# Loading x 4 to 7 ahead of wg, another order of the gate and next q groups, and WO behind its block in the first and last super tile

## The edit

Chunks 4 and 5 have their statistics ahead of the issue of wg, and wg's load follows them. SyncE's store of XR 0 goes behind the loads of x 8 to 11, which now wait for wg. TensorE transposes x 4 and 5 and runs the first half of super tile 1's q groups ahead of all gate groups; gate groups 2 and 3 come after the second half. The banks of the first 20 groups follow a list of their own, ScalarE and VectorE follow the new order, and the first scores wait for three gates where they waited for two and for the v copies. In phase two, WO follows its projection in the first super tile; the last two blocks' WO both follow the last projection, and VectorE scales block 30 after the last count.

```diff
@@ -180,10 +180,12 @@
 
     KINDS = "qkvg"
     NE = 20
-    GORDER = ([(0, kind, i) for kind in KINDS for i in range(4)]
-              + [(1, "q", i) for i in range(4)]
+    GORDER = ([(0, kind, i) for kind in "qkv" for i in range(4)]
+              + [(0, "g", 0), (0, "g", 1)] + [(1, "q", i) for i in range(4)]
+              + [(0, "g", 2), (0, "g", 3)]
               + [(1, kind, i) for i in range(4) for kind in "kvg"]
               + [(s, kind, i) for s in range(2, NS) for i in range(4) for kind in KINDS])
+    GBANK0 = (0, 1, 2, 4, 5, 6, 7, 0, 1, 2, 4, 5, 6, 4, 0, 1, 2, 7, 5, 6)
     GNUM = {key: n for n, key in enumerate(GORDER)}
     PORDER = [key for key in GORDER if key[1] in "qk"]
     PNUM = {key: n for n, key in enumerate(PORDER)}
@@ -194,7 +196,7 @@
 
     def gbank(g):
 
-        return (0, 1, 2, 4, 5, 6, 7)[g % 7] if g < NE else (g - NE) % 3
+        return GBANK0[g] if g < NE else (g - NE) % 3
 
     def gprev(g):
 
@@ -401,26 +403,27 @@
             bank_free(gnum(0, "v", i))
             vgroup(0, i)
 
-        for i in range(4):
-            if i % 2 == 0:
-                e.wait_ge(d_wt["wg"][i // 2], 16)
+        xt(4)
+        e.wait_ge(v_xr, 5)
+        xt(5)
+        e.wait_ge(v_xr, 6)
+        for j in range(4):
+            bank_free(gnum(1, "q", j))
+            qkg(1, "q", j, 0, 2 * CH)
+        e.wait_ge(d_wt["wg"][0], 16)
+        for i in range(2):
             bank_free(gnum(0, "g", i))
             qkg(0, "g", i)
-            if i == 0:
-                xt(4)
-            elif i == 1:
-                e.wait_ge(v_xr, 5)
-                xt(5)
-                e.wait_ge(v_xr, 6)
-                for j in range(4):
-                    bank_free(gnum(1, "q", j))
-                    qkg(1, "q", j, 0, 2 * CH)
         xt(6)
         e.wait_ge(v_xr, 7)
         xt(7)
         e.wait_ge(v_xr, 8)
         for j in range(4):
             qkg(1, "q", j, 2 * CH, SW)
+        e.wait_ge(d_wt["wg"][1], 16)
+        for i in range(2, 4):
+            bank_free(gnum(0, "g", i))
+            qkg(0, "g", i)
 
 
         for s in range(1, NS + 1):
@@ -453,10 +456,11 @@
                 if ca:
                     e.wait_ge(v_at, ca)
                 else:
-                    e.wait_ge(a_v, 4)
+                    e.wait_ge(a_th, 3)
+                scores(ca)
+                if ca == 0:
+                    e.wait_ge(a_th, 4)
                     e.wait_ge(v_qf, 8)
-                    e.wait_ge(a_th, 2)
-                scores(ca)
                 e.wait_ge(g_qg, ca + 1)
                 e.wait_ge(v_sb, 2 * ca + 1)
                 carried(ca)
@@ -486,18 +490,25 @@
             for f in range(32 * s, 32 * s + 32):
                 if s:
                     fcs(f)
-            for n in range(8 * s, 8 * s + 8):
-                if n == 0:
-
-                    wom(0)
-                    wom(1)
-                    pjs(0, 0, 28)
-                    pjs(1, 0, 28)
-                    pjs(0, 28)
-                    pjs(1, 28)
-                elif n > 1:
+            if s == 0:
+
+                wom(0)
+                wom(1)
+                pjs(0, 0, 28)
+                pjs(1, 0, 28)
+                pjs(0, 28)
+                pjs(1, 28)
+                for n in range(2, 8):
+                    pjs(n)
+                    wom(n)
+            else:
+                for n in range(8 * s, min(8 * s + 8, NB - 2)):
                     wom(n)
                     pjs(n)
+        for n in (NB - 2, NB - 1):
+            pjs(n)
+        for n in (NB - 2, NB - 1):
+            wom(n)
 
     def act_program(e):
         def xnorm0(c):
@@ -590,26 +601,24 @@
             e.activation(GQF[:, ft * P:(ft + 1) * P], r1t, AF.Exp, scale=NLGF[:, ft:ft + 1]
                          ).then_inc(a_tb, 1)
         vcopy(0, 1)
+        xnorm0(4)
         vcopy(0, 2)
         for h in range(H):
             o = ((h % 2) * 4 + h // 2) * P
             e.activation(DMASK[:, o:o + P], tsc, AF.Exp, scale=NLGB[:, h:h + 1]
                          ).then_inc(a_tb, 1)
         vcopy(0, 3)
-        xnorm0(4)
+        for c in range(5, 8):
+            xnorm0(c)
         gate(0, 0)
-        xnorm0(5)
         gate(0, 1)
-        xnorm0(6)
-        gate(0, 2)
-        xnorm0(7)
-        gate(0, 3)
+        if NCH > 8:
+            lnsum(8)
+            lnsq(8)
         for i in range(4):
             phi(1, "q", i)
-            if i == 0 and NCH > 8:
-                lnsum(8)
-            if i == 2 and NCH > 8:
-                lnsq(8)
+        gate(0, 2)
+        gate(0, 3)
         for s in range(1, NS):
             for i in range(4):
                 cn = 4 * (s + 1) + i + 1
@@ -784,14 +793,14 @@
                 phi(0, kind, i)
         bn(4)
         bn(5)
+        bn(6)
         xrcopy(4)
         xrcopy(5)
+        bn(7)
         e.wait_ge(a_tb, 21)
         e.tensor_tensor(out=tiles(DMASK, H), in0=tiles(DMASK, H),
                         in1=zmask.unsqueeze(1).to_broadcast([P, H, P]), op=ALU.mult
                         ).then_inc(v_su, 1)
-        bn(6)
-        bn(7)
         xrcopy(6)
         xrcopy(7)
         for i in range(4):
@@ -841,9 +850,11 @@
                 for k in range(5):
                     count(n, k)
                 gg(n)
-                ot(n)
+                if n < NB - 2:
+                    ot(n)
         for k in range(5):
             count(NB - 1, k)
+        ot(NB - 2)
         gg(NB - 1)
         ot(NB - 1)
         e.wait_ge(d_xo[(NB - 1) % 3], 16 * ((NB - 1) // 3 + 1))
@@ -910,17 +921,20 @@
         for i in range(2):
             wload(wq, wq_d, i * D, (i + 1) * D, d_wq[i])
         scale_bias(0)
+        scale_bias(1)
         for i in range(2, 4):
             wload(wq, wq_d, i * D, (i + 1) * D, d_wq[i])
-        scale_bias(1)
         for i in range(2):
             wload(wk, wk_d, i * 2048, (i + 1) * 2048, d_wt["wk"][i])
             scale_bias(2 + i)
-        for name, buf, src in (("wv", wv, wv_d), ("wg", wg, wg_d)):
-            for i in range(2):
-                wload(buf, src, i * 2048, (i + 1) * 2048, d_wt[name][i])
-        for c in range(4, 8):
-            scale_bias(c)
+        for i in range(2):
+            wload(wv, wv_d, i * 2048, (i + 1) * 2048, d_wt["wv"][i])
+        scale_bias(4)
+        scale_bias(5)
+        for i in range(2):
+            wload(wg, wg_d, i * 2048, (i + 1) * 2048, d_wt["wg"][i])
+        scale_bias(6)
+        scale_bias(7)
         e.wait_ge(a_tb, 21)
         qgm(0)
         if NCH > 8:
@@ -1018,12 +1032,13 @@
         e.dma_start(out=cb[:], in_=cb_d).then_inc(d_cb, 16)
         for c in range(4):
             xload(c)
-        xstore(0)
         e.wait_ge(d_wt["wv"][1], 16)
         for c in range(4, 8):
             xload(c)
+        e.wait_ge(d_wt["wg"][1], 16)
         for c in range(8, min(12, NCH)):
             xload(c)
+        xstore(0)
         xstore(1)
         for s in range(1, NS + 1):
             for i in range(4):
```

## What the kernel has to compute

```python
xn = layernorm(x)                              # x: 8 x 4096 x 1024
q, k = phi(xn @ W_Q.T), phi(xn @ W_K.T)        # phi(u) = elu(u) + 1, 8 heads of 64
v = xn @ W_V.T
S, z = gamma * S + k v^T, gamma * z + k        # for each token, one after another
out = (q S) / (q z + EPS)
gate = sigmoid(xn @ W_g_w.T + W_g_b)
s = (out * gate) @ W_O.T
h = square(relu(xn @ W_fc.T)); y = h @ W_proj.T   # 4096 wide
g = silu(number_of_spikes(y) / 5)              # five steps of a spiking neuron
return x + s * g
```

## The kernel as it stood

| what | value |
|---|---|
| device time, median of 3 runs | 1278.67 us (1278.24 to 1278.88) |
| the profiled execution's own time | 1278.07 us |
| its span on the slowest core | 1276.5 us (all cores 1274.7 to 1276.5) |
| TensorE matmul busy | 1226.0 us, 96% of the span |
| VectorE / ScalarE / GpSimd busy | 699.5 / 379.2 / 219.9 us |
| chain that ended last: TensorE, DMA | 92%, 3% |
| TensorE busy in the first four of 40 slices, tenths | 5, 7, 8, 9 |
| DMA busy in the same slices, tenths | 9, 7, 6, 8 |

### Its profile

One profiled execution on the slowest core, in us unless ns is written; L12 is line 12 of the kernel. 1 busy time (PEld: TensorE's weight loads), 2 busy tenths in 40 slices (PEclk: granted clock), 3 DMA queues, 4 the chain that ended last, 5 costly groups with the idle time before them and its releaser, 6 DMA issues.

```text
span 1276.5 us, 18380 instructions; the slowest of 8 cores (1274.7 to 1276.5 us)
## 1 busy us (share of the span) xinstructions
PE 1226.0 (96%) x6722; PEld 591.1 (46%) x6850; DVE 699.5 (55%) x1098; ACT 379.2 (30%) x642; POOL 219.9 (17%) x296
## 2 busy tenths in 40 slices
PE   5789999999998999999999999999999999999996
PEld 3355555555543444444444444444444444444443
DVE  4267777776734553654465346536544654465365
ACT  4566666654220032013102300320131023003200
POOL 3145545432201100110011011001100110010011
PEclk9899999999999999999999999999999999999998
DMA  9769888621982211220122022112301220222021
GB/s 191 152 140 181 171 164 170 143 72 32 146 162 53 70 38 33 64 70 17 50 67 67 1 66 72 44 34 60 73 17 50 67 63 4 66 66 50 1 59 50
DMA packets 40889, 98.85 MB, mean 77 GB/s; under 512 B 4321, under 2 KB 12642, under 8 KB 38754
## 3 DMA queue, kind: packets, MB, share of 16 engines
q1 hardware_dynamic: 34320, 75.64, 21.6%
q0 software_dynamic: 6336, 22.02, 13.5%
q10 hardware_dynamic: 146, 0.00, 0.0%
HBM read 90.31 MB, written 29.36 MB: 94 GB/s over the span
## 4 chain that ended last, share of the span: by engine, by line
PE 92%; DMA 3%; DVE 2%; issue 1%; ACT 1%; POOL 1%; SPq 0%; DVEq 0%; ACTq 0%; POOLq 0%
PE pb L331 34%; PE pb L350 34%; PE pb L248 11%; PE pb L369 4%; PE pb L261 4%; DMA wv_sb<-wv 1%; DMA XB<-x_tok 1%; PE pb L235 1%; DVE AT L674 1%; PE pb L297 1%; PE pb L276 1%; PE pb L308 1%; PE pb L315 1%; PE pb L268 1%; DVE AC L733 0%
## 5 line engine op out<-in xcount | busy, mean ns | idle before, releaser
L350 PE MATMUL pb<-pj_sb,HF 128*128 128x512 bf16 x2008 | 450.4, 379 | 2.1
L331 PE MATMUL pb<-XRF,fc_sb 128*128 128x512 bf16 x1756 | 385.9, 379 | 1.9
L350 PEld LDWEIGHTS pb<-pj_sb,HF 128*128 128x128 bf16 x2048 | 200.6, 98 | 242.4 <-issue 1.3
L718 DVE TENSOR_TENSOR HF<-RL,pb 128x512 bf16<-128x512 bf16 x256 | 175.8, 687 | 231.3 <-ACT RL L559 231.3
L331 PEld LDWEIGHTS pb<-XRF,fc_sb 128*128 128x128 bf16 x1792 | 175.3, 98 | 211.4
L559 ACT ACTIVATE RL<-pb 128x512 bf16<-128x512 f32 x256 | 152.8, 597 | 321.6 <-PE pb L331 312.7
L972 POOL TENSOR_TENSOR OT<-OT,XO 128x512 f32<-128x512 f32 x63 | 79.6, 1263 | 808.9 <-DVE OT L748 808.9
L733 DVE SCALAR_TENSOR_TENSOR AC<-pb,AC 128x512 bf16<-128x512 f32 x256 | 176.7, 690 | 7.8
L564 ACT ACTIVATE TG<-AC 128x512 bf16<-128x512 bf16 x64 | 40.2, 629 | 441.9 <-DVE AC L733 441.9
L729 DVE TENSOR_SCALAR AC<-pb 128x512 bf16<-128x512 f32 x64 | 44.2, 691 | 165.6 <-PE pb L350 165.6
L369 PE MATMUL pb<-wo_sb,YBF 128*128 128x512 bf16 x250 | 65.7, 383 | 5.4 <-DVE OT L748 5.1
(11 more groups left out here) (88 smaller groups left out, 872.6 us busy)
## 6 DMA issues: line engine op xcount, KB each, us to landing
XB<-x_tok SPq DMA_DIRECT2D x32, 512.0 KB, 9.7
XO<-x_tok SPq DMA_DIRECT2D x64, 256.0 KB, 4.7
out<-OT SPq DMA_DIRECT2D x64, 256.0 KB, 3.4
fc_sb<-fc POOLq DMA_DIRECT2D x16, 512.0 KB, 10.0
pj_sb<-pj POOLq DMA_DIRECT2D x16, 512.0 KB, 13.1
XRF<-xr_s SPq DMA_DIRECT2D x7, 1024.0 KB, 5.7
xr_s<-XRB SPq DMA_DIRECT2D x4, 1024.0 KB, 10.7
xr_s<-XRA SPq DMA_DIRECT2D x4, 1024.0 KB, 7.4
```

The costliest lines, as they stand in the source:

```text
L331: m = e.matmul(fbank(f), fc[:, (ft * 8 + dk) * P:(ft * 8 + dk + 1) * P], xr[:, dk * SW:(dk + 1) * SW], start=dk == 0, stop=dk == 7)
L350: m = e.matmul(bank[3 + n % 3], HF[:, ft * SW + t * CH:ft * SW + (t + 1) * CH], pj[:, ft * D + d * FH:ft * D + (d + 1) * FH], start=ft == ...
L718: e.tensor_tensor(out=HF[:, ft * SW:(ft + 1) * SW], in0=RL[f % 2][:], in1=fbank(f), op=ALU.mult)._wait_ge(a_rf, f + 1).then_inc(v_h, 1)
```

## Forecast, written ahead of the run

TensorE was taken to bound the kernel nearly everywhere, so only its waits could be bought back: 9 (head) + 5.1 (WO's wait for OT) + 1.7 (end) = 15.8 us, giving 1263 us, range 1259 to 1268.

## Timing with the edit

Run time went down by 1.1%.

The changed kernel takes 1265.25 us, against 1278.67 us: 13.4 us less, a ratio of 0.989 with a 95% interval of 0.9876 to 0.9904. In some executions the cores of one die are granted a lower clock; such times are left out of the comparisons and of what follows. The profiled execution took 1265.25 us, with a span of 1263.7 us on its slowest core, core 4, which was the slowest before too.

What follows compares the result with a forecast made beforehand.

Steps and rivals of the forecast that it cites:

- Head: Start of the kernel up to the first scores: they begin near 66 us instead of 75.56, 9 us, or 7 to 11.
- wv's wait: After the first super tile's k groups: with XRB's store moved behind, wv lands near 33.5 us, not 37.16; 2.66 us vanish.
- the one from the v groups to x 4: In the head: v groups end near 40.5 us instead of 45, then x 4 to 7 have the transfers to themselves.
- the 3 us of waiting for x 5: In the head: about 3 us of waiting remain, as x 5's normalisation stands behind the mask on ScalarE.
- WO in the first super tile: Second phase, first super tile: WO's third block waits 5.1 us for OT; behind its projection it finds it done.
- The end: End of the kernel: two WO blocks of 0.86 us leave the path ahead of the last projection, 1.7 us.
- The other side: Head: late wg takes 23.6 us, landing near 65 us; head loses about 10 us, time 1282 us; slower by over 0.2%: 0.02.

## Afterwards

### Why the prediction was right, and which terms were mis-sized

The forecast was 1263 us, faster by 15.8: 9 us from the head, 5.1 us from a wait of TensorE for OT at WO's third block, 1.7 us from the end. The kernel gained 13.4 us, by these mechanisms, with two terms too large and one too small.

**The main cause.** TensorE bounded the kernel, and the change removed places where it stood still. In the first super tile of phase two, WO (the projection of the recurrence's output) waited 5.1 us for OT, the scaled result of an earlier block; with WO behind its projection and the new end alone, the kernel gained 7.8 us (1271.51 us against 1279.31). The new head alone gained 6.2 us (1273.1 us). Most of the head's gain is had with one edit: with only the store of the first super tile's XR moved behind the loads of x 8 to 11, the kernel gained 4.6 us (1274.7 us).

**Head: 9 us forecast, 6.2 measured, and the slowest core's path shows 5.0 up to phase two.** The forecast had the first super tile's v groups end at 40.5 us, TensorE go on to the transpose of x 4 (the first chunk of the next super tile) without a wait, stand about 3 us for x 5 and three times 1 us, and start the first scores at 66 us instead of 75.56. That wv's wait would go was right: it fell from 2.66 to 0.27 us on core 4, the slowest. The step that failed is the one from the v groups to x 4, whose wait the forecast put at nothing. On core 4 the v groups ended at 41.73 us, 1.2 us late, and TensorE then stood 2.96 us for x 4. Another 1.6 us came behind x 4, and the scores started at 71.78 us, 5.8 us behind the forecast. On cores 3 and 7, where the wait for x 4 was at most 0.42 us, they started at 66.5 us, as forecast, with some luck: x 4's transposes came at 39.3 us there, 1.2 us ahead of the forecast, and made up for the slower work behind them. x 4 to 7 did have the transfers to themselves, but they are asked for only when wv has landed, and no other load stands behind wv: from 33 to 38 us the DMA engines of core 4 were busy for 0.08 of the time.

What was lost behind x 4 is mostly the clock. The half of next q's groups behind the waits for x 4 and x 5 took 5.13 us instead of the 3.65 us of the other half. I had forecast the 3 us of waiting for x 5, but not that TensorE comes out of such waits at a lower clock: between 45 and 55 us its granted clock was 0.54 on core 4, a mixture of the two levels 1.2 and 2.4 GHz.

```profile
45.00:55.00 10.00, 5.56 (x37) 4.06 (x35) 3.35 (x6) 6.16 (x13) 4.25 (x9) 0.54 0.61 107
55.00:65.00 10.00, 7.94 (x64) 5.45 (x64) 1.38 (x2) 6.22 (x10) 1.82 (x5) 1.00 0.95 363
```

These are stretches of core 4 after, with the busy time of TensorE, its weight loads, VectorE, ScalarE and GpSimd, the granted clock, the DMA share and GB/s.

The new order also gave back part of what x 4 gained. In the mean of the cores x 4's statistics started 8.7 us earlier (46.02 to 37.37 us; 6.6 us on core 4), the scores only 5.6 us (74.67 to 69.03 us). With the store's move alone the scores started at 69.29 us, so by then the rest of the new head had added almost nothing: with the new order and wg asked for early they started at 73.26 us, and holding wg back made up for it. The reason is x 5, whose transpose waits 3.4 to 3.8 us on every core, because ScalarE builds the mask ahead of x 5's normalisation. The way from x 4's statistics to the scores was 28.6 us in the mean before and 31.7 after. With the mask put behind that normalisation it was 28.5: the wait for x 5 was 1.49 us on the slowest core, the scores started at 65.50 us, and the whole kernel took 1262.22 us, about 3 us less.

**WO in the first super tile: 5.1 us forecast, 6.6 measured.** From the first WO to the next super tile's fc, core 4 went from 68.75 us to 62.16. The wait itself was 5.09 us; of the other 1.5 us the WO block behind the wait (1.86 us against 1.03) and the projection behind that (7.61 us against 7.07) make 1.4, which the forecast left out. In the 4 us from 396 us on, the granted clock before was 0.58, and it is 1.00 at the same place of the kernel after:

```profile
396.00:400.00 4.00, 3.40 (x10) 1.31 (x11) 3.82 (x6) 0.01 (x1) 1.26 (x1) 0.58 0.17 66
393.00:397.00 4.00, 4.00 (x20) 1.85 (x19) 3.13 (x5) 0.63 (x1) 0.00 (x0) 1.00 0.45 131
```

The same happened behind the 3.3 us wait ahead of the first scores, which the change removed too: the granted clock before was 0.66 from 75 to 80 us, and another 1.2 us were won on core 4 between the scores and phase two. The Trainium skill, "TensorE: Matmul & The Clock Gate", What's actually happening, says that the throttled state is the default and activity releases it; these traces agree, with 0.58 behind the wait and 1.00 without it.

**The end: 1.7 us forecast, 0.6 left.** The two WO blocks did leave the path, and the last projection ended 1.7 us earlier by it. But VectorE's scaling of block 30 now comes just ahead of the last GG (VectorE's product that makes the last block's gate), so that GpSimd's add of x to block 30 runs beside GG, and GG took 1.79 us instead of 0.69. With that add held until GG's end, GG took 0.69 us on all cores and the last VectorE add, which then ran beside it, 1.12 us instead of 0.69. The Trainium skill, "SBUF — State Buffer", Who interferes with whom, says that a VectorE instruction with two inputs in SBUF contends with a GpSimd instruction that reads SBUF. The trace agrees: GG and the last add have two such inputs, and 1.79 and 1.12 us are the numbers; OT's scaling, with one input in PSUM, kept its 0.69 us beside the same add.

**The other side** was that wg, asked for late, would take 23.6 us again. It took 6.5 us: wv, which stands ahead of it in its queue, had landed at 35.5 us when wg was asked for at 44.66. With wg asked for early, the kernel took 1268.31 us, 11.0 us less than before where the whole change made 13.4. x 4 then shares the transfers with wg again: its statistics start at 41.55 us in the mean, against 37.37.

**What stays open.** Why one core of each pair gets its x 4 some 2 to 4 us ahead of the other isn't settled. No run here took the neighbour's transfers away, and none asked for x 4 before wv had landed, which would tell what the dry stretch ahead of x 4 is worth.

### What to carry to other kernels

A wait of an engine that bounds the kernel costs its length and the slower work behind it: read the durations of the instructions behind the wait, here 1.86 us for a block of 1.03, before sizing its removal. At a start where transfers are the limit, move what nobody waits for, such as a store to be read much later, behind the loads; it gave 4.6 us with one edit here. Size such a gain on the slowest core and not in the mean, and follow it to the point that bounds the kernel: x 4's statistics came 8.7 us earlier in the mean, the first scores 5.6. Look also at which instructions of VectorE and GpSimd a reordering puts beside each other.

### What the runs showed of the hardware that was not expected

Neighbouring cores part company where wg is held back. Over all executions compared here, the two cores of a pair 0 and 1, 2 and 3, 4 and 5, 6 and 7 ended 1.8 us apart in the mean in the kernel before (up to 5.6 us), 3.1 us in the kernel after, 3.4 us with the head alone and 4.2 us with the mask late (up to 7.3 us). With only WO or only the store moved it was 1.8 and 1.7 us, as before, and 2.1 us with wg asked for early in the kernel after. Which core of a pair is ahead changed from run to run. The Trainium skill, "HBM Reference", Specifications (TRN2), says that the two cores of a domain share its bandwidth; the pattern by pairs agrees with sharing, but no run here shows the mechanism.

One store of 1 MB weighed more on the start than its share of bytes: I put it at 3.5 us of transfer, and with it moved away x 4's statistics started 5.2 us earlier in the mean (46.02 to 40.77 us). The two stand in different queues, as GpSimd asks for wv and SyncE for the store, and not in shared ones as the forecast put it. No run shows why the store weighed more.
